# PV moved from the end of a step to behind its second score, and the context copy from behind the first exponential of a step to behind the third

## The edit

TensorE issues PV behind score 1 of a step and the maxima matmul that follows it, ahead of slot A and of scores 2 and 3, where it stood behind score 3, ahead of slot B. ScalarE copies a finished context behind the third exponential of the step in which the last PV of a group is now made, where it did so behind the first exponential of the next step. The amount of work is the same.

```diff
--- before.py
+++ after.py
@@ -565,15 +565,6 @@
                 maxima(0, 1)
                 score(1)
                 maxima(0, 0)
-                for u in uses(b, s, "A"):
-                    shared(b, u, d)
-                score(2)
-                maxima(1, 1)
-                score(3)
-                maxima(1, 0)
-                if (b, s) == (-1, 11):
-                    late_router()
-
                 n = STEPS * b + s - 1
                 if 0 <= n < STEPS * B:
                     pb, ps_ = (b if s else b - 1) % 2, (s - 1) % STEPS
@@ -587,6 +578,15 @@
                         last = nc.tensor.matmul(ps_ctx[32 * j:32 * j + 32, :], v_st[pb][:, pk, G * pg + j, :],
                                                 probs[:, 4 * (ps_ % 2) + j, :], start=(pk == 0), stop=(pk == NT - 1))
                     last.then_inc(pv_done, 1)
+                for u in uses(b, s, "A"):
+                    shared(b, u, d)
+                score(2)
+                maxima(1, 1)
+                score(3)
+                maxima(1, 0)
+                if (b, s) == (-1, 11):
+                    late_router()
+
                 for u in uses(b, s, "B"):
                     shared(b, u, d)
 
@@ -717,11 +717,13 @@
                     exps(0, 1)
                 for u in uses(b, s - 1, "B"):
                     shared(b, u, d)
+                if live:
+                    exps(1, 3)
                 n = STEPS * b + s - 1
-                if n >= NT and n % NT == 0 and n // NT <= GROUPS * B:
-                    copy_context(n // NT - 1, b, d)
+                if n >= NT - 1 and n % NT == NT - 1 and n // NT < GROUPS * B:
+                    copy_context(n // NT, b, d)
                 if live:
-                    exps(1, 4)
+                    exps(3, 4)
                 for u in uses(b, s, "A"):
                     shared(b, u, d)
                 if (b, s) == (-2, 7):
```

## The program it belongs to

```python
xn = layernorm(x)
q, k, v = heads(xn @ W_Q.T), heads(xn @ W_K.T), heads(xn @ W_V.T)   # 16 heads of 8
q, k = rope(q), rope(k)
attn = softmax(einsum('bhqd,bhkd->bhqk', q, k) / sqrt(8))
ctx = einsum('bhqk,bhkd->bhqd', attn, v)
a = ctx @ W_O.T
w, idx = top_k(softmax(xn @ Wg.T), 2);  w = w / w.sum()
f = sum over the two experts e of w_e * (silu(xn @ W1[e].T) * (xn @ W3[e].T)) @ W2[e].T
out = x + a + f
```

## The kernel as it stood

| what | value |
|---|---|
| time, median of 3 runs | 679.47 us (678.57 to 679.96) |
| profiled execution, its own time | 680.46 us |
| its span in the trace | 678.6 us |
| mean granted TensorE clock | 0.948 |
| busy PE / DVE / ACT / POOL | 84% / 72% / 59% / 38% |
| score matmuls, L544 | x512, 171.6 us busy; idle before them 43.0, of which 36.3 until the exponential L713 |
| exponentials, L713 | x512, 599 ns each; idle before them 117.7 us |
| maximum reductions, L908 | x256, 1220 ns each |
| PV, L587 | x1024 records, 139.7 us busy |
| 102 to 476 us (live attention ahead of the experts, 432 scores): other slot A work | ctxn transposes L471 4.6 us busy, 4.2 idle before; xn transposes L481 2.0 + 1.3; output product L474 8.1; qrot and krot L495 6.8 + 6.8, 2.2 + 1.7 idle before |
| the same stretch: slot B work | v L491 7.3 us; q and k L495 6.8 + 6.8 |

### Profiler output for the unedited kernel

One profiled execution on the slowest core, in us unless ns is written; L12 is line 12 of the kernel. 1 busy time (PEld: TensorE's weight loads), 2 busy tenths in 40 slices (PEclk: granted clock), 3 DMA queues, 4 the chain that ended last, 5 costly groups with the idle time before them and its releaser, 6 DMA issues.

```text
span 678.6 us, 11964 instructions
## 1 busy us (share of the span) xinstructions
PE 571.7 (84%) x3580; PEld 256.0 (38%) x3581; DVE 488.5 (72%) x870; ACT 398.1 (59%) x844; POOL 255.2 (38%) x403
## 2 busy tenths in 40 slices
PE   4447888889889888898888888888999999999783
PEld 2222222322222222132222222123888888888421
DVE  6977588788878879998877888886444444444375
ACT  1003576776776876678677678776444444444491
POOL 4341006104312500613665666660334444343341
PEclk9855799999999999999999999999999999999896
DMA  6775050660462355162065047110111212121283
GB/s 177 156 158 91 1 105 7 156 123 9 118 123 52 96 94 104 44 128 66 18 157 123 24 111 165 41 46 24 56 56 56 61 54 58 54 62 51 68 213 116
DMA packets 63939, 58.06 MB, mean 86 GB/s; under 512 B 7196, under 2 KB 59932, under 8 KB 62348
## 3 DMA queue, kind: packets, MB, share of 16 engines
q1 hardware_dynamic: 59576, 48.63, 31.8%
q0 software_dynamic: 4320, 8.89, 4.2%
HBM read 28.78 MB, written 28.32 MB: 84 GB/s over the span
## 4 chain that ended last, share of the span: by engine, by line
PE 63%; ACT 15%; DVE 12%; issue 3%; DMA 3%; SPq 1%; ACTq 0%; DVEq 0%
PE ps L587 16%; PE ps L620 13%; ACT probs L713 12%; PE ps L544 11%; PE ps L641 7%; DVE negm L908 5%; PE ps L495 4%; PE ps L630 3%; ACT ctx_sb L753 2%; PE ps L557 2%; PE ps L491 2%; DMA k_st<-terms 2%; PE ps L474 1%; DVE rope_a L893 1%; DVE x_sb L1061 1%
## 5 line engine op out<-in xcount | busy, mean ns | idle before, releaser
L908 DVE TENSOR_REDUCE negm<-ps 128x2 f32<-128x1024 f32 x256 | 310.2, 1220 | 68.5 <-PE ps L557 65.6
L713 ACT ACTIVATE probs<-ps 128x512 f32<-128x512 f32 x512 | 281.2, 599 | 117.7 <-PE ps L544 117.2
L544 PE MATMUL ps<-q_st,k_st 51*128 51x512 bf16 x512 | 171.6, 392 | 43.0 <-ACT probs L713 36.3
L557 PE MATMUL ps<-k_st,q_st 48*128 48x512 bf16 x512 | 171.4, 404 | 8.0 <-DVE negm L908 7.9
L587 PE MATMUL ps<-probs,v_st 128*32 128x512 f32 x1024 | 139.7, 618 | 2.2 <-ACT ctx_sb L753 1.3
L544 PEld LDWEIGHTS ps<-q_st,k_st 51*128 51x128 bf16 x512 | 36.4, 94 | 208.7 <-ACT probs L713 170.0
L1251 POOL DMA_INDIRECT results<-v_stage,y_to x71 | 68.1, 959 | 110.9 <-DVE v_stage L1081 108.2
L620 PE MATMUL ps<-w_sb,xn 128*128 x284 | 97.5, 467 | 0.0
L1088 DVE TENSOR_TENSOR parts<-rest,ps 128x352 f32<-128x352 f32 x71 | 37.0, 521 | 80.7 <-PE ps L620 79.9
L1171 POOL CAST msplit<-negm 128x16 bf16<-128x16 f32 x32 | 6.8, 212 | 227.4 <-DVE negm L908 227.4
L775 ACT COPY parts<-ps 128x256 f32<-128x256 f32 x71 | 26.4, 372 | 87.2 <-PE ps L630 87.2
(11 more groups left out here) (152 smaller groups left out, 531.1 us busy)
## 6 DMA issues: line engine op xcount, KB each, us to landing
terms<-parts SPq DMA_DIRECT2D x32, 192.0 KB
q_st<-terms SPq DMA_DIRECT2D x16, 384.0 KB, 5.6
k_st<-terms SPq DMA_DIRECT2D x16, 384.0 KB, 8.5
slots<-blank SPq DMA_DIRECT2D x12, 387.0 KB, 6.6
xt<-slots SPq DMA_DIRECT2D x71, 64.5 KB, 1.8
terms<-parts SPq DMA_DIRECT2D x32, 128.0 KB
w_sb<-in_w SPq DMA_DIRECT2D x16, 176.0 KB
x_sb<-in_x SPq DMA_DIRECT2D x8, 256.0 KB, 4.8
```

Source lines behind the costliest of these rows:

```text
L544: nc.tensor.matmul(score_bank(b, s, j), k_st[par][own, h // 2, kb * P:(kb + 1) * P], q_st[par][own, h // 2, :], start=True, stop=True).the ...
L557: last = nc.tensor.matmul(ps_m[:, 2 * half + hh, :], q_st[mb][own, 2 * mg + pr, qb * P:(qb + 1) * P], k_st[mb][own, 2 * mg + pr, :], start ...
L713: nc.scalar.activation(probs[:, n % 8, :], score_bank(b, s, j), ACT.Exp, scale=float(HD) ** -0.5).then_inc(probs_made, 1)
L908: nc.vector.tensor_reduce(negm[:, g % 2, qb, 2 * pr:2 * pr + 2], ps_m[:, 2 * half:2 * half + 2, :], axis=AX.X, op=ALU.max, negate=True).th ...
```

## Measured

Slower: a run takes 2.4% more time than it did.

The changed kernel takes 694.87 us (692.94 to 698.22, 4 runs) where the kernel before takes 679.02 us (678.17 to 679.96, 4 runs): ratio 1.0238, 95% interval 1.0193 to 1.0284. It is slower, by 15.9 us; the interval lies above 1 but takes in 1.02, so that a loss of more than 2% is not settled. Its profiled execution took 693.78 us, with a span of 691.9 us.

The account below looks back on a forecast made before the run. No engine is saturated; a loop of scores, exponentials and PV sets the step. A's 58 us less B's 21 is 37 us worse gross; less 12.4 of waits and 3 of overhang, about +22 net: 701 us, range 688 to 712.

Parts of the forecast that it names:

- The loop is a mirror: Plain step: "pair, pair, PV" becomes "pair, PV, pair", the same loop, so the step stays at about 2.95 us.
- PV waits for nothing new: PV behind score 1: no new wait, since score 1 already waits for the previous step's last exponential.
- The copy moves with PV and keeps its price: Context copy on ScalarE: moves along with PV, still costing about half a microsecond in one step of four.
- Slot A pays in full, slot B moves into the wait: Shared TensorE matmuls: A's 58 us now add in full, B's 21 us enter the wait; gross 37 us worse.
- slot A behind PV: Shared A matmuls on TensorE, until now in the wait between score pairs: behind PV they add in full, 58 us.
- slot A's overhang before: "Out" matmuls that overhang the wait in the kernel before: some 3 us already paid, taken off the loss.
- waits of slot A before, for a bank just filled by slot B: TensorE idle ahead of A matmuls, for banks B just filled: goes away, 4.2 + 4.2 + 4 us.
- slot B into the wait: Shared B matmuls, paid in full before: move into TensorE's wait for exponentials, saving 7.3 + 13.6 = 21 us.
- plain step, 16 x 0.06: Steps without shared work: forecast unchanged at about 2.95 us, so no gain or loss from them.
- The strongest case against, 667 us: A work behind PV also overlaps the exponentials; only removed waits and evener spacing count: about 667 us; faster given 0.07.

## Review

### Why the prediction was right, and where its sum was off

The prediction was 701 us, range 688 to 712, slower; 694.87 us were measured, against 679.02 before.

**The main cause.** In a plain step of the kernel before, TensorE waits about half a microsecond between the two score pairs for the exponentials that free their banks, and slot A's shared work stood in that wait and cost almost nothing as far as it fitted. Two rows of the kernel before, the start of score 2 in a step with a context transpose and in a plain one:

```profile
...
310.08 0.39 PE L544 MATMUL ps<-q_st,k_st 51*128 51x512 bf16 x1
...
315.96 0.39 PE L544 MATMUL ps<-q_st,k_st 51*128 51x512 bf16 x1 [0.53 <-ACT probs L713]
...
```

Both stand 1.14 us behind score 0 of their step (308.94 and 314.82): the transposes fill the wait of 0.53 us and delay nothing. The change puts PV ahead of slot A. The loop then waits at another place, between the second pair of a step and the first of the next, and slot A stands behind PV, where it delays the next scores in full: a context transpose by 0.59 us. With PV and the context copy left in their new places and only the shared work moved back into the wait (slot A ahead of score 0, slot B behind PV) the kernel took 674.05 us, less than before. And slot A's transposes of the maxima, issued twice, changed the kernel before from 678.86 to 678.9 us (ratio 0.9995, 0.998 to 1.0009) and the changed one from 694.87 to 703.25 us.

**The loop is a mirror: right, to 0.06 us.** It was said that "pair, pair, PV" and "pair, PV, pair" are the same loop seen from another score. A step without shared work takes 2.94 us before, from score 0 to score 0, and 2.88 us after, from score 2 to score 2. The difference of 0.06 us a step was not foreseen and lowered the loss by about 1 us a batch.

**PV waits for nothing new: wrong in the last eight steps.** It was said that PV at its new place waits for nothing that score 1 has not waited for. Up to the last eight steps it holds: all of PV's 8.4 us of waits on the page of the changed kernel lie behind the experts. In those steps four banks let a score run four exponentials ahead, so that score 1 no longer waits for the last exponential of the step before, and PV in the middle of the step does. Waits of TensorE behind the experts, in the kernel before and in the changed one:

```profile
...
PE ps L467 <- DVE ctxn L877: 5.4, 1, 5.4
...
PE ps L587 <- ACT ctx_sb L753: 1.3, 2, 0.7
PE ps L587 <- ACT probs L713: 0.8, 1, 0.8
...
```

```profile
...
PE ps L578 <- ACT probs L713: 8.4, 8, 1.4
PE ps L467 <- DVE ctxn L879: 1.3, 1, 1.3
...
```

PV waits 8.4 us for exponentials there instead of 0.8 (and no longer 1.3 for the copy), and the last pair of scores starts 27.5 us behind the first one after the experts (650.49 to 678.0), where it was 22.7 us (638.09 to 660.8). It shows as 0.9 us only: before, the last context transposes waited 5.4 us for VectorE, which was busy combining the experts' results, and now they wait 1.3 us.

**The copy moves with PV and keeps its price: right.** In a step with only the copy and the transposes of the maxima the price is 3.43 - 2.94 = 0.49 us before and 3.57 - 2.88 - 0.20 (the transposes) = 0.49 us after. Left in its old place while PV moved, the copy costs far more: the kernel then took 722.4 us.

**Slot A pays in full, slot B moves into the wait: right in kind; this is where the sizes went wrong.** Prediction (its terms, taken over 432 scores, divided by the 6.75 batches that these make) and what the steps of the two timelines show, us in one batch, medians of batches 1 to 6:

| term | predicted | measured |
|---|---|---|
| slot A behind PV | +8.6 | +7.5: six transposes or groups of them of 0.59 (context 4, xn, ctxn) 3.5, output product 1.09, two rotated projections 2.11, maxima 4 x 0.20 |
| slot A's overhang before | -0.4 | -0.7: output product 0.22, the two rotated projections 0.26 each |
| waits of slot A before, for a bank just filled by slot B | -1.8 | -1.4: for v's bank 0.62 and 0.32 in two steps, for that of q and of k 0.24 each |
| slot B into the wait | -3.1 | -2.4: 3.4 before, of which q, k and v still show 0.45, 0.56 and 0.06 |
| plain step, 16 x 0.06 | 0 | -1.0 |
| sum | +3.3 | +2.0 (54.7 to 56.7) |

Slot A was mis-sized by 1.1 because the busy time of a group was taken as its price: four transposes that are busy for 0.66 us move the next score by 0.59, and those of the maxima, busy for 0.39 us, move it by 0.20: they start 0.88 us behind the start of PV, where scores and context transposes start 1.00 us behind it. The overhang was mis-sized because the rotated projections (1.06 us each, longer than the wait) were left out of it. The waits were over-counted: the list of groups before shows the same 4.2 us (2.6 and 1.6) in front of two kinds of transposes, 8.4 us in all, but part of each wait lay in time in which TensorE waited for the exponentials anyway. Slot B was taken as free in the wait, but q and k are longer than it, and k waits 0.24 us there for the bank that the rotated q has just filled.

The sum is 1.3 us a batch too high. Slot A, the overhang and the plain step put it 2.4 too high, the waits and slot B 1.1 too low, so it came out nearer than its terms did, which is in part luck. Batch 6 and what there is of batch 7 lose more than the median batch (3.7 and 3.0 us), and the whole was 22 us predicted against 15.9 measured.

The same sizes hold where the terms differ: batch 6 has no projections or xn transposes left to make for later batches. What remains is 4 x 0.59 + 0.59 + 1.09 + 4 x 0.20 - 0.22 - 0.96 = 3.7 us; the timelines show 49.25 and 52.90 us, 3.65 us.

The strongest case against, 667 us, had work behind PV overlap the exponentials as well as work in the wait. It is refuted: the doubled transposes that cost nothing in the wait made the kernel 8.4 us longer behind PV.

The Trainium skill, on the page "TensorE: Matmul & The Clock Gate", section "The mechanism", says that matmuls are strictly first in, first out in start and in end. This case agrees: in a step of the changed kernel the input of the maxima's transposes was complete at 203.02 us, and they started at 206.09, behind the PV of 205.21; and eight transposes instead of four behind PV held the scores back by 0.22 us more.

### What to carry to other kernels

When a loop waits once in every turn, filler work is free in that wait as far as it fits, and paid in full elsewhere: before moving an instruction, find the wait in the timeline, ask where it will be after the move, and move the filler with it. A group's price is the distance by which it moves the next start, not its busy time; read it from two steps, with and without it. Moving the consumer of a buffer (PV) obliges its releaser (the copy) to move too, and four banks in a part of the kernel can change which wait holds there.

### What was not expected of the hardware

- The first exponential of a step starts later behind its score than the third does. In the timeline of the changed kernel:

```profile
...
328.18 0.39 PE L544 MATMUL ps<-q_st,k_st 51*128 51x512 bf16 x1
...
328.66 1.08 ACT L713 ACTIVATE probs<-ps 128x512 f32<-128x512 f32 x2 [0.78 <-PE ps L544]
...
330.77 0.39 PE L544 MATMUL ps<-q_st,k_st 51*128 51x512 bf16 x1
...
331.19 1.08 ACT L713 ACTIVATE probs<-ps 128x512 f32<-128x512 f32 x2 [1.45 <-PE ps L544]
...
```

  0.48 us from the score of 328.18 (a score 0) to its exponential, 0.42 us from that of 330.77 (a score 2); ScalarE stood idle ahead of both, and the bank and sizes are the same. It is so throughout batches 1 to 6 of this trace: 0.48 us for the 16 first and 0.42 us for the 96 third exponentials ahead of which ScalarE stood idle for more than 0.2 us. In the program the first exponential has a second wait ahead of it, for PV two steps before. This fits the 0.06 us of the plain step, since the exponential behind PV is the first one before and the third one after; that the extra wait is the cause was not tried. The Trainium skill, on the page "Perfetto Trace Analysis", section "Identifying Dependency Chains", says that an instruction which waits on several engines may get separate semaphore instructions ahead of it. This case's trace agrees: ScalarE has one at 328.60 us, ahead of the exponential of 328.66, and none ahead of that of 331.19.
- The granted clock moved with small changes of the order of work: means of 0.95 and 0.96 over two stretches (the higher level, 2.4 GHz, for most of each and 1.2 GHz for the rest) of the kernel with the copy put back, in which PV waited for ScalarE, and 1.00 in the same stretches of the changed kernel; in 70 to 85 us 0.80 in the trace of before against 1.00 in that with the doubled transposes, which has nearly the same program. Why it differs between such traces stays open.
